# A second buffer for the residual input, new orders of steps and jobs, and a later folding of weights in a three-layer attention kernel

## What was changed

The residual gets its own copy of the input, `xres`, reloaded after the projection; `xT` is then reloaded after keys and values. The jobs are put into other parts, and the stages within a step into other orders on all engines but GpSimd. The folding of gains and means into the weights, which stood ahead of all work on TensorE and ScalarE, becomes `prepare_weights`, called at round 0, behind the first keys and the first tile's scores. The folded weights have tiles of their own (`kWg`, `vWg`, `w1n`, `oWn`, `w2n`), and GpSimd zeroes `kx[2]`.

```diff
--- before.py
+++ after.py
@@ -49,31 +49,27 @@
 PARTS = 3
 SCHEDULE = {
-    1: [('acc', 0, -1, 0), ('acc', 0, -1, 1), ('acc', 0, -1, 2), ('ff2', 0, -1, 0)],
-    3: [('attT', 1, -1, 0), ('var', 0, -1, 2)],
-    5: [('proj', 1, -1, 0)],
-    6: [('value', 0, 0, 0)],
-    7: [('key', 1, 0, 0)],
-    8: [('value', 1, 0, 0), ('var', 1, -1, 1)],
-    9: [('attT', 2, -2, 0)],
-    10: [('proj', 2, -2, 0)],
-    11: [('var', 2, -2, 1)],
-    14: [('value', 2, -1, 0)],
-    15: [('ff1', 2, -2, 0)],
-    16: [('key', 2, -1, 0), ('ff1', 2, -2, 1)],
-    17: [('ff1', 2, -2, 2)],
-    18: [('acc', 2, -2, 0)],
-    19: [('acc', 2, -2, 1)],
-    20: [('ff1', 2, -2, 3)],
-    21: [('acc', 2, -2, 2)],
-    22: [('ff2', 2, -2, 0)],
-    24: [('attT', 0, 0, 0)],
-    25: [('var', 2, -2, 2)],
-    27: [('proj', 0, 0, 0)],
-    28: [('var', 0, 0, 1)],
-    30: [('key', 0, 1, 0)],
-    32: [('ff1', 0, 0, 0), ('ff1', 0, 0, 1)],
-    34: [('ff1', 0, 0, 2), ('ff1', 0, 0, 3)],
+    0: [('acc', 0, -1, 0)],
+    1: [('acc', 0, -1, 1)],
+    2: [('attT', 1, -1, 0)],
+    3: [('acc', 0, -1, 2)],
+    4: [('value', 0, 0, 0)],
+    6: [('ff2', 0, -1, 0)],
+    7: [('var', 0, -1, 2), ('key', 1, 0, 0)],
+    10: [('proj', 1, -1, 0), ('value', 1, 0, 0), ('var', 1, -1, 1), ('attT', 2, -2, 0)],
+    12: [('proj', 2, -2, 0)],
+    13: [('var', 2, -2, 1)],
+    15: [('value', 2, -1, 0), ('key', 2, -1, 0)],
+    16: [('ff1', 2, -2, 0), ('ff1', 2, -2, 1)],
+    17: [('ff1', 2, -2, 2), ('acc', 2, -2, 0), ('acc', 2, -2, 1)],
+    21: [('ff1', 2, -2, 3)],
+    22: [('acc', 2, -2, 2)],
+    23: [('ff2', 2, -2, 0)],
+    25: [('var', 2, -2, 2), ('key', 0, 1, 0)],
+    27: [('attT', 0, 0, 0)],
+    28: [('proj', 0, 0, 0)],
+    29: [('var', 0, 0, 1)],
+    32: [('ff1', 0, 0, 0), ('ff1', 0, 0, 1), ('ff1', 0, 0, 2), ('ff1', 0, 0, 3)],
 }
 NORMED = ("proj", "ff2")
 ORDER = [job for part in sorted(SCHEDULE) for job in SCHEDULE[part]]
@@ -185,9 +181,12 @@
     return layer, d - (layer == 2), r % TB
-def rounds(eng, step):
+def rounds(eng, step, rest=None):
+
     for i in range(FIRST_ROUND, LOOP_FROM):
+        if i == 0 and rest:
+            rest()
         for r in range(STEPS):
             step(i, r)
     with eng.Fori(LOOP_FROM, LOOP_TO) as i:
...
@@ -230,6 +229,7 @@
         small = sb("small", [P, 4])
         xT = sb("xT", [P, 2, TOK])
+        xres = sb("xres", [P, 2, TOK])
         x1T = sb("x1T", [P, TOK])
         xfT = sb("xfT", [P, TOK])
         yT = sb("yT", [P, TOK])
...
@@ -358,25 +364,31 @@
             sp.dma_start(ge[:], gumbel.rearrange("l h s c -> (l h) s c")).then_inc(loaded, 16)
             sp.dma_start(al[:], alphas.rearrange("l h s c -> (l h) s c")).then_inc(loaded, 16)
             sp.dma_start(xT[:, 0], x_groups[0][0]).then_inc(x_loaded[0], 16)
-            sp.dma_start(oWn[:], oW).then_inc(weights_loaded, 16)
-            sp.dma_start(w2n[:], w2).then_inc(weights_loaded, 16)
-            sp.dma_start(cols[:], vectors).then_inc(weights_loaded, 16)
-            for dst, a in ((kWT, kW), (vWT, vW), (w1T, w1), (b1c, b1)):
+            sp.dma_start(kWT[:], kW).then_inc(keys_loaded, 16)
+            sp.dma_start(cols[:], vectors).then_inc(keys_loaded, 16)
+            sp.dma_start(gam[:, 0, :], gammas.rearrange("l h a b -> (l h a b)").partition_broadcast(P)).then_inc(gammas_loaded, 16)
+            for dst, a in ((vWT, vW), (w1n, w1), (oWn, oW), (w2n, w2), (b1c, b1)):
                 sp.dma_start(dst[:], a).then_inc(weights_loaded, 16)
-            sp.dma_start(gam[:, 0, :], gammas.rearrange("l h a b -> (l h a b)").partition_broadcast(P)).then_inc(gammas_loaded, 16)
             def step(i, r):
                 for part in range(PARTS * r, PARTS * r + PARTS):
                     for _, kind, layer, c, _ in jobs_in(part, 1):
+                        if kind == "value" and layer < 2 and exists(i, c) and exists(i, c + 1):
+
+                            sp.wait_ge(ready["key"], job_count(i, "key", layer, c))
+                            sp.wait_ge(ready["value"], job_count(i, "value", layer, c))
+                            sp.dma_start(xT[:, layer], x_groups[layer][i + (c + 1)]).then_inc(x_loaded[layer], 16)
                         if kind == "proj" and layer < 2 and exists(i, c) and exists(i, c + 1):
                             sp.wait_ge(ready["proj"], job_count(i, "proj", layer, c))
-                            sp.dma_start(xT[:, layer], x_groups[layer][i + (c + 1)]).then_inc(x_loaded[layer], 16)
+                            sp.dma_start(xres[:, layer], x_groups[layer][i + (c + 1)]).then_inc(xres_loaded[layer], 16)
                         if kind == "key" and exists(i, c):
                             sp.wait_ge(done["key"], job_count(i, "key", layer, c))
-                            if first(i, c):
+                            if first(i, c) and layer < 2:
                                 sp.wait_ge(layer_zeroed, layer + 1)
+                            if first(i, c) and layer == 2:
+                                sp.wait_ge(last_zeroed, 1)
                             for h in range(H):
                                 rows = slice(h * DK, (h + 1) * DK)
                                 sp.dma_start(kx[layer][rows, h, :], kh[rows, layer, :]).then_inc(kx_filled[layer], 16)
@@ -386,6 +398,8 @@
                             sp.dma_start(out[i + c], outT[:]).then_inc(stored, 16)
             sp.dma_start(xT[:, 1], x_groups[1][0]).then_inc(x_loaded[1], 16)
+            for n in range(2):
+                sp.dma_start(xres[:, n], x_groups[n][0]).then_inc(xres_loaded[n], 16)
             rounds(sp, step)
             sp.wait_ge(stored, 16 * GROUPS)
...
@@ -404,28 +418,33 @@
                 last.then_inc(wT_ready, 1)
-            pe.wait_ge(setup_pool, CENTRE_DONE)
-            pe.wait_ge(weights_loaded, WEIGHT_LOADS * 16)
-            centred_transposes(psJ[2], [oWn[:, l, :] for l in range(L)])
-            for n in range(2):
-                centred_transposes(psJ[n], [w2n[:, n, c * P:(c + 1) * P] for c in range(FC)])
-
-            def column(k, first_one, more=()):
-                nc.tensor.matmul(psT[:, k], *first_one, start=True, stop=not more, skip_group_check=True)
-                for n, (weights, at, vector) in enumerate(more):
-                    nc.tensor.matmul(psT[:, at], weights, vector, start=False, stop=n == len(more) - 1, skip_group_check=True)
-
-            column(slice(OB * L, OB * L + L), (centre[:], cols[:, OB, :]), [(centre[:], slice(OB * L + 2, OB * L + 3), cols[:, B1, 1:2])])
-            column(slice(BF2 * L, BF2 * L + L), (centre[:], cols[:, BF2, :]),
-                   [(centre[:], slice(BF2 * L + l, BF2 * L + l + 1), cols[:, B1, l:l + 1]) for l in (0, 2)])
-            column(slice(0, L), (identf[:], cols[:, HKB, :]), [(kWT[:, 2], slice(2, 3), cols[:, B1, 1:2])])
-            column(slice(L, 2 * L), (identf[:], cols[:, VB, :]), [(vWT[:, 2], slice(L + 2, L + 3), cols[:, B2, 0:1])])
-            for n, l in enumerate((0, 2)):
-                at = 8 * L + n * FC
-                column(slice(at, at + FC), (identf[:], b1c[:, l, :]),
-                       [(w1T[:, n, k * P:(k + 1) * P], slice(at + k, at + k + 1), cols[:, B1, l:l + 1]) for k in range(FC)])
-            nc.tensor.matmul(psT[:, TOK - 1:TOK], identf[:], cols[:, HKB, 0:1], start=True, stop=True).then_inc(wT_ready, 1)
-            pe.wait_ge(wT_done, WT_DONE)
+            def prepare_weights():
+
+                pe.wait_ge(setup_pool, CENTRE_DONE)
+                pe.wait_ge(keys_loaded, 32)
+                pe.wait_ge(weights_loaded, WEIGHT_LOADS * 16)
+                pe.wait_ge(done["key"], 1)
+                centred_transposes(psJ[2], [oWn[:, l, :] for l in range(L)])
+                for n in range(2):
...
+                nc.tensor.matmul(psT[:, TOK - 1:TOK], identf[:], cols[:, HKB, 0:1], start=True, stop=True).then_inc(wT_ready, 1)
+                pe.wait_ge(wT_done, WT_DONE)
+                pe.wait_ge(folded, FOLDS)
             def scores(i, layer, c, t):
...
@@ -498,7 +519,9 @@
                     transposes(dst, [att[:, layer, t, :] for t in range(TB)], ready[kind])
                 elif kind == "proj":
-                    nc.tensor.matmul(dst[:], centre_g[:, 1] if layer == 2 else centre[:], x1T[:] if layer == 2 else xT[:, layer],
+                    if layer < 2:
+                        pe.wait_ge(xres_loaded[layer], line(i, 16, 16 * (c + 1)))
+                    nc.tensor.matmul(dst[:], centre_g[:, 1] if layer == 2 else centre[:], x1T[:] if layer == 2 else xres[:, layer],
                                      start=True, stop=False)
                     pe.wait_ge(done["attT"], count("attT"))
                     if layer == 2:
@@ -535,14 +558,14 @@
             def step(i, r):
                 jobs(i, PARTS * r)
+                stage(i, r, 1, causal)
                 stage(i, r, 3, logitsT)
                 jobs(i, PARTS * r + 1)
-                stage(i, r, 1, causal)
                 stage(i, r, -1, scores)
```

(131 more changed lines are left out.)

## What the kernel has to compute

```python
k = (key @ p['kW'].T + p['kb'])...; q = (query @ p['kW'].T + p['kb'])...; v = (values @ p['vW'].T + p['vb'])...
def attention(...):
    sc = softmax(where(dam, q k^T / sqrt(dk), NEG)) * src_mask * dam
    dist = sqrt(clip((sum(sc) - cumsum(sc)) * |i - j|, 0))
    te = clip(exp(dist * -softplus(gammas)), 1e-5, 1e5)
    scores = softmax(where(src_mask & dam, scores * te, NEG))
    return scores @ v
x = layernorm(query + concat @ p['oW'].T + p['ob'], ln1_g, ln1_b)
if apply_pos:                                   # layers 0 and 2
    ff = relu(x @ p['w1'].T + p['b1']) @ p['w2'].T + p['b2']
    x = layernorm(x + ff, ln2_g, ln2_b)

y = transformer_layer(1, qa, qa, qa, True, P(0))
x = transformer_layer(1, q, q, q, False, P(1))
x = transformer_layer(0, x, x, y, True, P(2))
```

## The kernel as it stood

| what | before |
|---|---|
| median of 3 runs (lowest to highest) | 1237.03 us (1236.67 to 1237.08) |
| profiled execution, and its span | 1237.03 us, 1235.3 us |
| TensorE busy | 1085.4 us (88%) |
| VectorE busy | 1004.8 us (81%) |
| ScalarE busy | 936.7 us (76%) |
| GpSimd busy | 762.7 us (62%) |
| window 572 to 644 us: TensorE, VectorE, ScalarE, GpSimd busy | 66.65, 62.72, 58.61, 46.55 us |

### Its profile

The page is one execution under the profiler, slowest core; times in us unless marked ns, Lnnn a source line. Parts: engine busy times, 40 slices in busy tenths (PEclk is TensorE's granted clock), DMA queues, the critical chain, the costliest instruction groups (busy, mean ns, idle before and its releaser), DMA issues.

```text
span 1235.3 us, 21633 instructions
## 1 busy us (share of the span) xinstructions
PE 1085.4 (88%) x6654; PEld 524.9 (42%) x6654; DVE 1004.8 (81%) x1849; ACT 936.7 (76%) x1653; POOL 762.7 (62%) x609
## 2 busy tenths in 40 slices
PE   3677799999999999999999989999999999998856
PEld 3243344444444444444444444444444444444422
DVE  5666979888897988889897988889798888989360
ACT  2465788787978888787888878798888888787642
POOL 4363866667575766766576666757576676757250
PEclk8679999999999999999999999999999999999966
DMA  5000010100010000000000010001000001000000
GB/s 125 16 13 22 20 24 10 34 17 25 20 31 17 25 21 14 25 26 25 17 27 24 9 34 17 25 19 32 17 25 22 12 26 27 26 18 18 5 13 9
DMA packets 25109, 28.87 MB, mean 23 GB/s; under 512 B 10564, under 2 KB 12532, under 8 KB 25076
## 3 DMA queue, kind: packets, MB, share of 16 engines
q1 hardware_dynamic: 20424, 26.89, 8.0%
q10 hardware_dynamic: 4652, 1.57, 0.7%
HBM read 10.87 MB, written 4.98 MB: 13 GB/s over the span
## 4 chain that ended last, share of the span: by engine, by line
PE 56%; DVE 20%; issue 12%; ACT 6%; DMA 2%; SPq 2%; POOL 1%; DVEq 0%; POOLq 0%; ACTq 0%
PE psS L442 10%; PE psJ L521 9%; PE psJ L512 9%; PE psO L468 5%; DVE W L776 4%; PE psT L397 4%; DVE E L751 4%; DVE W L759 3%; PE psS L439 3%; DVE neg L744 3%; PE psJ L493 2%; PE psJ L519 2%; PE psJ L485 2%; PE psJ L501 2%; DVE neg L780 2%
## 5 line engine op out<-in xcount | busy, mean ns | idle before, releaser
L924 POOL TENSOR_TENSOR W<-W,rden 128x512 f32<-128x512 f32 x192 | 201.4, 1049 | 255.5 <-DVE rden L769 255.3
L917 POOL TENSOR_TENSOR W<-W,decay 128x512 f32<-128x512 f32 x192 | 244.3, 1272 | 161.0 <-DVE W L759 161.0
L928 POOL TENSOR_TENSOR W<-W,neg 128x512 f32<-128x512 f32 x192 | 316.1, 1646 | 11.4 <-DVE neg L780 11.4
L759 DVE TENSOR_TENSOR_SCAN W<-E,keep 128x512 f32<-128x512 f32 x192 | 267.3, 1392 | 8.3 <-ACT E L593 7.9
L442 PE MATMUL psS<-kx,kh 128*64 128x512 f32 x768 | 213.6, 635 | 0.0
L744 DVE TENSOR_REDUCE neg<-psS 128x8 f32<-128x512 f32 x192 | 129.0, 672 | 96.6 <-PE psS L442 96.5
L593 ACT ACTIVATE E<-E 128x512 f32<-128x512 f32 x192 | 120.2, 626 | 66.0 <-DVE E L751 65.6
L468 PEld LDWEIGHTS psO<-vx,PT 128*64 128x64 f32 x3072 | 116.1, 141 | 126.3 <-issue 109.5
L598 ACT ACTIVATE W<-W,small 128x512 f32<-128x512 f32 x192 | 138.0, 719 | 35.0 <-POOL W L924 34.9
L776 DVE SCALAR_TENSOR_TENSOR W<-W,psS 128x512 f32<-128x512 f32 x192 | 129.5, 674 | 13.3 <-ACT W L609 13.3
L512 PE MATMUL psJ<-xfT,w1T 128*128 128x512 f32 x256 | 132.8, 623 | 3.7 <-DVE xfT L820 3.7
(11 more groups left out here) (102 smaller groups left out, 1396.0 us busy)
## 6 DMA issues: line engine op xcount, KB each, us to landing
kx<-kh SPq DMA_DIRECT2D x384, 32.0 KB, 1.9
xT<-in_ctx SPq DMA_DIRECT2D x16, 256.0 KB, 2.6
xT<-in_x SPq DMA_DIRECT2D x16, 256.0 KB, 2.7
out<-outT SPq DMA_DIRECT2D x16, 256.0 KB, 2.0
skew<-hidden ACTq DMA_DIRECT2D x1, 768.0 KB
hT<-skew ACTq DMA_DIRECT2D x2, 384.0 KB, 5.5
kx<-in_L_xattn_w SPq DMA_DIRECT2D x1, 512.0 KB, 4.1
w1T<-in_L_xattn_w SPq DMA_DIRECT2D x1, 512.0 KB, 5.8
```

The source lines that it names most:

```text
L759: nc.vector.tensor_tensor_scan(W[t][:, ::-1], E[t][:, 1:H * S + 1][:, ::-1], keep[:, BMASK[layer]][:, ::-1], 0.0, ALU.add, ALU.mult).then_ ...
L917: nc.gpsimd.tensor_tensor(W[t][:], W[t][:], decay[:, layer], ALU.mult).then_inc(decay_done, 1)
L924: nc.gpsimd.tensor_tensor(per_head(W[t][:]), per_head(W[t][:]), over_keys(rden1[:, t]), ALU.mult).then_inc(dist_done, 1)
L928: nc.gpsimd.tensor_tensor(per_head(W[t][:]), per_head(W[t][:]), over_keys(neg2[:, t]), ALU.add).then_inc(shift2_done, 1)
```

## Forecast, written ahead of the run

TensorE was taken to bound the steady rounds, busy 66.7 us of a 72 us window. The terms summed as 1237 - 20 - 10 + 3 = 1210 us; predicted 1209 us, range 1180 to 1232.

## Timing with the edit

Change in run time: -4.9%.

The kernel after takes 1175.35 us (1172.95 to 1176.66, 4 runs) against 1236.85 us for the kernel before, run beside it: ratio 0.9505, 95% interval 0.9484 to 0.9526, or 61.5 us less. The profiled execution spans 1171.2 us, that of before 1235.3.

The account below looks back on a forecast made before the run.

Parts of the forecast that it names:

- the term that gave it: Key matmul's wait for x in steady rounds: its removal was the largest gain counted, 20 us.
- The new orders counted as nothing: Stage orders inside a step: tighter pairs (projection, values, variance in one part) against weighted sums issued earlier, counted as nothing.
- tighter pairs of jobs: Projection, values and variance in one part; variance matmuls might stall TensorE about 3 us a round: 1250 us, slower 0.13.
- The wait for x, counted as 20 us won: Key matmul at L485, waiting for x's load: 3.4 us a round, about 50 us over fifteen, 40% counted.
- TensorE as the bound, at most 5 us a round to win: Steady rounds: TensorE busy 66.7 of 72 us, so at most about 5 us a round, some 75 in all.
- The first round's chain, counted as 10 us: First round, load over keys and expanded keys to next scores, 84.88 to 96.34 us: 10 of 11.5 us won.
- The folding, counted as 3 us lost: Weight folding moved behind first scores: first exponential at the same time, or some 6 us later at half clock; 3 us lost.

## Looking back

### Why the prediction was wrong

The forecast was faster, 1209 us with a range of 1180 to 1232; the kernel takes 1175.35 us, 61.5 us less than before where 28 were forecast. That the direction came out right was luck: the term that gave it won nothing when it was tried alone, and what carried the gain had been counted as nothing.

The main cause of the measured gain is the order of TensorE's work inside a step, together with the job parts and the VectorE order that go with it. Issuing the weighted sums ahead of the third part's jobs, and not behind them, is the line that carries it: put back alone it makes a steady round 69.82 us in place of 66.75, and the kernel took 1224.21 us in one run. With TensorE's whole order put back the kernel takes 1229.29 us, 54 of the 61.5 us gone. VectorE then waits 14.6 us in three rounds at reciprocals of those sums, and its other work stands behind them; in three rounds of the kernel after it never waits there.

- **The new orders counted as nothing.** This step failed. They carry some 50 us: with the old orders on three engines the changed kernel takes 1226.88 us. The prediction named the earlier weighted sums and set them off against tighter pairs of jobs without asking who waits for the sums. The pairs were feared to stall TensorE some 3 us a round: the variance matmuls' weight loads wait 2.1 us a round for squares, where they waited 1.4 before, and the round is shorter all the same.
- **The wait for x, counted as 20 us won (40% of 3.4 us a round).** This step failed too. The 3.4 us were read too high: the 7.2 us in them are four waits, and three rounds hold three (5.5 and 3.1 us from 512 to 724 us, or 2.9 us a round). And removing the wait alone, with the second buffer in the kernel before, won nothing in a round at full clock (70.10 us with it and without): 2.4 us of waits for x went, and 2.6 us of TensorE's waits for VectorE and GpSimd came. In all that kernel took 1253.0 us against 1239.5 beside it: behind one of those waits TensorE ran at half clock in twelve of thirteen rounds, at 1.4 us or more each. A wait of the busiest engine was taken for time of the round. What the buffer does is let the new parts stand: they make the next keys ahead of the projection that still reads the old input. What it is worth together with the new orders was not measured.
- **TensorE as the bound, at most 5 us a round to win.** This held: 3.35 us of it were won. The Trainium skill ("Perfetto Trace Analysis", section "Optimization Strategy") advises to find the gaps on the engine one optimizes for, and what ends them, and to make that come sooner. This case agrees for TensorE's wait for VectorE ahead of the scores, which is 7.2 us in three rounds with the weighted sums last and 2.5 with them first, and differs for the gap at the keys, whose end came sooner and moved nothing.
- **The first round's chain, counted as 10 us.** From the second block's start to the third's it went from 39.6 us to 35.2, 4.4 us. The second buffer alone gave 39.2, and buffer, new parts and later folding with the old orders 38.6. So the early load was a small part of that too.
- **The folding, counted as 3 us lost.** It costs nothing and wins nothing: with the folding put ahead of the first keys again the kernel takes 1173.26 us. Behind the first scores it ran at nearly full clock (0.99), the first exponential came at 36.2 us and not at 38.8 or later, and of the head start of 7.3 us at the first tile 0.3 us were left at the fifth.

What stays open: how much the new job parts give by themselves, since the new orders were not run with the old parts. With VectorE's order alone put back the kernel took 1198.91 us, 23.6 more. Why is not shown: with the old one GpSimd waits 51.6 us in three rounds for the first reciprocals and with the new one 19.6, but all its waits for VectorE together are 58.6 and 54.8, and no run moved that line alone. And the late weighted sums cost more than VectorE's stand at early reciprocals: with the sums late and the reciprocals moved down VectorE's list, 1.13 of the 3.07 us a round came back.

### What to carry to other kernels

A wait of the busiest engine is worth its length only if the work behind it does not soon wait for something else; look at what ends its next wait before counting any of it. When engines run fixed lists, ask of each result how soon it is read at the head of another engine's list, and issue the results that hold up others ahead of bulk work whose result is read later. Orders on two engines go together: the new VectorE order here won 24 us with TensorE's new order, and with TensorE's old one nothing was won by VectorE's and ScalarE's together.

### What the hardware showed beyond that

Taking a wait away made the kernel slower, and the clock was part of it: the idle time at the keys moved to waits for VectorE and GpSimd (one of them 1.99 us in place of 1.07), the granted clock of the stretch behind that one fell to half, and twelve of thirteen rounds took 1.4 us longer or more. The length of the wait alone does not decide: the first of the thirteen had the same 1.99 us and kept the full clock, and in the kernel before a wait of 1.73 us once kept it and once did not. And the steady round at full clock is regular to some hundredths of a us, so one profile tells an effect of 0.5 us a round (the causal masks' place, 67.30 against 66.75).
